# Counts and places of TensorE's filler products in a two-stream kernel set anew from one rule

**Profiler page.** The page is one execution under the profiler, slowest core; times in us unless marked ns, Lnnn a source line. Parts: engine busy times, 40 slices in busy tenths (PEclk is TensorE's granted clock), DMA queues, the critical chain, the costliest instruction groups (busy, mean ns, idle before and its releaser), DMA issues. The chain is left out here.

```text
span 1445.7 us, 28280 instructions
## 1 busy us (share of the span) xinstructions
PE 1288.7 (89%) x10866; PEld 777.4 (54%) x10866; DVE 945.8 (65%) x2923; ACT 724.3 (50%) x1245; POOL 439.5 (30%) x763
## 2 busy tenths in 40 slices
PE   6799888999889997899879998899988998889998
PEld 4554554446644565445654456544565445654456
DVE  6896477347973479734897448864498645874257
ACT  3166435744366444664446543475435753457443
POOL 1024101650026500264013630046300472017730
PEclk9899999999999999999999999999999999999999
DMA  3100001000020000100001000020010100011000
GB/s 121 44 2 2 8 23 37 9 9 14 10 52 2 9 18 13 45 1 9 22 9 45 2 9 23 1 52 2 8 30 1 45 1 1 1 52 45 2 2 16
DMA packets 37207, 28.85 MB, mean 20 GB/s; under 512 B 7960, under 2 KB 36304, under 8 KB 37072
## 3 DMA queue, kind: packets, MB, share of 16 engines
q1 hardware_dynamic: 37072, 27.04, 6.9%
HBM read 5.90 MB, written 2.10 MB: 6 GB/s over the span
## 5 line engine op out<-in xcount | busy, mean ns | idle before, releaser
L1009 DVE TENSOR_REDUCE left<-bank 128x4 f32<-128x512 f32 x280 | 184.6, 683 | 29.8 <-PE bank L1273 28.0
L860 ACT ACTIVATE right<-bank 128x512 f32<-128x512 f32 x280 | 158.5, 596 | 82.8 <-PE bank L1383 73.6
L816 ACT ACTIVATE left<-bank 128x512 f32<-128x512 f32 x280 | 160.3, 598 | 78.4 <-PE bank L1294 76.9
L730 POOL TENSOR_SCALAR_AFFINE_SELECT left<-left 128x512 f32<-128x512 f32 (+1 forms) x144 | 83.0, 591 | 330.1 <-ACT left L816 295.9
L1207 PE MATMUL bank<-right,pairs 128*128 128x512 f16 x588 | 158.0, 391 | 13.6 <-DVE right L1088 6.7
L750 POOL TENSOR_SCALAR right<-right 128x1024 f32<-128x1024 f32 x168 | 152.6, 908 | 14.7
L730 POOL TENSOR_SCALAR_AFFINE_SELECT right<-right 128x256 f32<-128x256 f32 (+1 forms) x240 | 99.4, 426 | 151.5 <-ACT right L860 141.9
L1271 PE MATMUL bank<-left 128*128 128x512 f16 (+1 forms) x448 | 118.2, 312 | 29.5 <-DVE left L1009 21.6
L1109 DVE SCALAR_TENSOR_TENSOR right<-bank,right 128x128 f32<-128x128 f32 x448 | 125.9, 343 | 11.8 <-PE bank L1359 6.8
L1409 PE MATMUL bank<-right 128*32 128x256 f32 (+3 forms) x1792 | 133.1, 435 | 0.0
L1359 PEld LDWEIGHTS bank<-ew,right 128*128 128x128 f32 x896 | 114.1, 191 | 27.7 <-DVE right L1098 13.0
(11 more groups left out here) (276 smaller groups left out, 2244.1 us busy)
## 6 DMA issues: line engine op xcount, KB each, us to landing
right<-right SPq DMA_DIRECT2D x168, 64.0 KB, 2.0
left<-left SPq DMA_DIRECT2D x168, 32.0 KB, 1.8
left<-x_dram SPq DMA_DIRECT2D x7, 256.0 KB, 2.9
out_dram<-right SPq DMA_DIRECT2D x7, 256.0 KB, 2.3
left<-left SPq DMA_DIRECT2D x24, 64.0 KB, 2.0
right<-right SPq DMA_DIRECT2D x24, 32.0 KB, 1.9
wo<-wo_dram SPq DMA_DIRECT2D x1, 512.0 KB, 3.8
ew<-ew_dram SPq DMA_DIRECT2D x1, 512.0 KB, 4.2
```

What stands on the lines that cost most here:

```text
L730: return pool.affine_select(out=v, in_=v, compare_op=ALU.is_ge, fill=fill, base=0, pattern=[[0, heads], [1, P]], channel_multiplier=-1)
L816: act.activation(h.probs[:, g % 2, u * S:(u + 1) * S], ps[:, :], ACT.Exp).then_inc(h.act, 1)
L860: act.activation(h.wts[:, p % 2, u * S:(u + 1) * S], ps[:, :], ACT.Square, bias=1.0, scale=FEAT ** -0.5).then_inc(h.act, 1)
L1009: dve.tensor_reduce(h.bmax[:, u * NT:(u + 1) * NT], ps[:, :].rearrange("p (b k) -> p b k", k=P), AX.X, ALU.max).then_inc(h.dve, 1)
```

**Old kernel.**

- median of 3 runs: 1447.62 us (1447.4 to 1450.02)
- span of the profiled execution: 1445.7 us
- TensorE matmul busy: 1288.7 us, 89%
- weight loads: 777.4 us, 54%
- VectorE: 945.8 us, 65%
- ScalarE: 724.3 us, 50%
- GpSimd: 439.5 us, 30%
- filler products (line 1184): 802 records, 107.4 us busy

**Reference program.**

```python
x = x + 0.5 * ffn0(layernorm(x))      # low rank 32, 512 hidden, gelu      ("low", "up0", "down0")
x = x + attn0(layernorm(x))           # 16 heads of 8, causal softmax       ("qkv0", "max", "shift", "exp", "pv0", "turn", "out0")
x = x + 0.5 * ffn0(layernorm(x))
x = x + 0.5 * moe(layernorm(x))       # shared experts and top 2 of 8       ("router", "gate", "expert")
x = x + attn1(layernorm(x))           # 16 heads, 2nd-order Taylor weights  ("qk1", "v1", "sq", "den", "num", "scale", "out1")
x = x + 0.5 * moe(layernorm(x))
```

**Modification.** The table of fillers is replaced. The key is (stream, turn, step), the value the number of fillers ahead of that step. In all there were 401 in 63 places and there are 378 in 78 places. The orders of all engines and everything else are as before.

```diff
--- before.py
+++ after.py
@@ -154,22 +154,26 @@
 }}
 
 WARM = {
-    ("A1", 0, "up0 1"): 6, ("A2", 0, "down0 0"): 8, ("A1", 0, "low 1"): 6, ("A2", 0, "out0"): 4,
-    ("A1", 0, "down0 2"): 4, ("A1", 1, "norm 0"): 19, ("A1", 1, "low 0"): 4, ("A2", 0, "down0 3"): 4,
-    ("A1", 1, "max 0"): 28, ("B2", 0, "split 2"): 2, ("B2", 0, "router 1"): 6, ("A1", 2, "exp 0"): 2,
-    ("B2", 1, "split 2"): 2, ("B2", 1, "router 1"): 4, ("B2", 2, "split 0"): 4, ("A1", 3, "up0 1"): 2,
-    ("A1", 3, "shift 0"): 2, ("B2", 2, "router 1"): 6, ("B2", 3, "split 0"): 8, ("A1", 4, "up0 1"): 2,
-    ("B2", 3, "scale 4"): 4, ("B2", 3, "router 1"): 6, ("B2", 4, "router 1"): 4, ("B2", 5, "split 0"): 15,
-    ("A1", 6, "down0 0"): 6, ("B2", 6, "split 0"): 16, ("A1", 0, "down0 0"): 3, ("A1", 0, "max 0"): 16,
-    ("A1", 0, "shift 0"): 12, ("A2", 0, "max 0"): 5, ("A1", 0, "exp 0"): 11, ("A2", 0, "norm 2"): 5,
-    ("A1", 1, "down0 0"): 3, ("A1", 1, "norm 1"): 3, ("B2", 0, "router 0"): 6, ("B2", 0, "scale 0"): 8,
-    ("B2", 0, "scale 4"): 5, ("A1", 2, "down0 0"): 5, ("A1", 2, "norm 1"): 7, ("A1", 2, "shift 0"): 6,
-    ("B2", 1, "scale 0"): 8, ("A1", 2, "norm 2"): 3, ("B2", 1, "scale 4"): 5, ("A1", 3, "down0 0"): 5,
-    ("A1", 3, "norm 1"): 7, ("B2", 2, "scale 0"): 8, ("B2", 2, "scale 4"): 6, ("A1", 4, "down0 0"): 5,
-    ("A1", 4, "norm 1"): 7, ("B2", 3, "scale 0"): 7, ("A1", 5, "down0 0"): 5, ("B2", 3, "split 2"): 4,
-    ("A1", 5, "norm 1"): 6, ("B2", 4, "split 0"): 5, ("B2", 4, "scale 0"): 10, ("B2", 4, "scale 4"): 6,
-    ("A1", 6, "norm 1"): 7, ("A1", 6, "shift 0"): 3, ("B2", 5, "scale 0"): 6, ("A1", 6, "down0 2"): 4,
-    ("B1", 0, "split 0"): 3, ("B2", 6, "split 1"): 7, ("B1", 0, "scale 0"): 5,
+    ("A1", 0, "low 0"): 2, ("A1", 0, "up0 0"): 1, ("A1", 0, "down0 0"): 4, ("A2", 0, "down0 1"): 1,
+    ("A1", 0, "norm 1"): 4, ("A1", 0, "qkv0"): 1, ("A2", 0, "norm 1"): 2, ("A2", 0, "qkv0"): 1,
+    ("A1", 0, "max 0"): 19, ("A1", 0, "shift 0"): 5, ("A2", 0, "max 0"): 9, ("A1", 0, "exp 0"): 14,
+    ("A1", 0, "low 1"): 1, ("A2", 0, "norm 2"): 6, ("A1", 0, "down0 2"): 4, ("A1", 0, "down0 3"): 1,
+    ("A2", 0, "low 1"): 1, ("A1", 1, "norm 0"): 17, ("A1", 1, "low 0"): 1, ("A1", 1, "up0 0"): 3,
+    ("A1", 1, "down0 0"): 4, ("A1", 1, "down0 1"): 1, ("A2", 0, "down0 3"): 1, ("A1", 1, "norm 1"): 4,
+    ("A1", 1, "qkv0"): 1, ("A1", 1, "max 0"): 30, ("B2", 0, "router 0"): 5, ("A1", 1, "shift 0"): 1,
+    ("A1", 1, "shift 1"): 2, ("B2", 0, "scale 0"): 8, ("A1", 1, "norm 2"): 1, ("B2", 0, "scale 4"): 5,
+    ("A1", 2, "down0 0"): 4, ("B2", 0, "router 1"): 4, ("A1", 2, "norm 1"): 7, ("B2", 1, "split 0"): 1,
+    ("A1", 2, "shift 0"): 5, ("A1", 2, "shift 1"): 2, ("B2", 1, "scale 0"): 8, ("A1", 2, "norm 2"): 1,
+    ("B2", 1, "scale 4"): 5, ("A1", 3, "down0 0"): 4, ("B2", 1, "router 1"): 4, ("A1", 3, "norm 1"): 7,
+    ("B2", 2, "split 0"): 6, ("B2", 2, "router 0"): 2, ("A1", 3, "shift 0"): 1, ("A1", 3, "shift 1"): 2,
+    ("B2", 2, "scale 0"): 8, ("B2", 2, "scale 4"): 5, ("A1", 4, "down0 0"): 4, ("B2", 2, "router 1"): 4,
+    ("A1", 4, "norm 1"): 7, ("B2", 3, "split 0"): 14, ("A1", 4, "shift 0"): 1, ("A1", 4, "shift 1"): 2,
+    ("B2", 3, "scale 0"): 8, ("B2", 3, "scale 4"): 5, ("A1", 5, "down0 0"): 4, ("B2", 3, "router 1"): 4,
+    ("A1", 5, "norm 1"): 7, ("B2", 4, "split 0"): 4, ("A1", 5, "shift 0"): 5, ("A1", 5, "shift 1"): 2,
+    ("B2", 4, "scale 0"): 8, ("A1", 5, "norm 2"): 1, ("B2", 4, "scale 4"): 5, ("A1", 6, "down0 0"): 4,
+    ("B2", 4, "router 1"): 4, ("A1", 6, "norm 1"): 7, ("B2", 5, "split 0"): 14, ("A1", 6, "shift 0"): 3,
+    ("A1", 6, "shift 1"): 2, ("B2", 5, "scale 0"): 6, ("A1", 6, "down0 2"): 4, ("A1", 6, "down0 3"): 1,
+    ("B2", 6, "split 0"): 10, ("B1", 0, "scale 0"): 2,
 }
 
 LOOP = {
```

**Effect.** New time over old: 0.9952, so close to no change.

| | before | after |
|---|---|---|
| median of 10 runs | 1449.86 us (1447.4 to 1451.94) | 1443.91 us (1439.49 to 1447.06) |
| ratio, 95% interval | | 0.9952 [0.9939, 0.9966] |
| the profiled execution | span 1445.7 us | time 1439.49, span 1437.5 us |

The changed kernel is 0.48% faster, some 6 to 7 us; the forecast was 1442 against 1447.6 us. The profiled execution of the changed kernel was its fastest, so its span is compared place by place and not as a whole.

The account below looks back on a forecast made before the run. The prediction took TensorE, 89% busy over the span, to bound the kernel. Its terms for tail, start and middle summed as 1447.6 - 3.0 - 1.3 - 1.2 = 1442.1 us, predicted as 1442 us, range 1436 to 1450.

Parts of the forecast that it names:

- the one on the clock: Near "shift 1", every turn: two added fillers come after the clock's fall has begun, so nothing gained or lost.
- 3.0 us for 19 fillers cut in the tail: B2's "split 0" and "split 1", B1's "split 0" and "scale 0": 19 fillers, 4.4 us, two thirds counted, 3.0 us.
- 1.2 us for 14 cut in the middle: At "split 2" and "router 1": fillers worth 3.3 us go; other engines' chains matter, so 1.2 us counted.
- A row of fillers with no idle time behind it ran past its data: Sign, on TensorE: fillers cost time only when issued after their data have come, shown by no idle time behind them.
- The start: A1's first "shift 0": 7 of 12 fillers go, 3.0 us at the low clock, of which 1.3 us counted.
- The strongest way to the other side: Full-clock stretches, as at "split 2", lose it with fewer fillers: 1452 us; chance of over 0.2% slower 0.20.
- Its five turns: Turns where fewer fillers, as at "split 2", would lose the full clock, at some 2 us each.
- The additions cost nothing: Fillers added across the table mostly land in idle time, so they were counted at no cost.

**Why the time came out as forecast, and for which reasons not.**

The main cause: two fillers ahead of the step "shift 1" of the softmax attention, in each of six turns, shorten the stretch at TensorE's lower clock that recurs there. The kernel before with only these twelve fillers added is 5.5 us faster (ratio 0.9962 [0.9950, 0.9975]), of a whole change that measured 0.9952 [0.9939, 0.9966]. In the traces of the three kernels that have these fillers, one trace each, no pass out of 18 has a stretch of 6.8 us at the lower clock near "shift 1"; in the five kernels that lack them it is 21 of 30. Inside such a stretch six matmuls of the expert layer take 2.76 us instead of 1.46, and the one pass that was read row by row became 1.45 us shorter.

**The step of the prediction that failed is the one on the clock.** It saw the fall of the clock near "shift 1" in every turn and said that two fillers that come after the fall has begun gain nothing. They do come after the fall, and they don't prevent it: of the 18 passes 14 still have 3.4 us at the lower level. But in the pass read closely they stand in 0.76 us of waiting inside the stretch, and the clock is back after 3.4 instead of 6.8 us. The prediction counted nothing for it. What it is worth depends on the rest of the table: 5.5 us when the twelve fillers are added alone to the kernel before, but 2.2 us (2.8 between the means) when they are taken out of the changed kernel.

**The prediction counted 3.0 us for 19 fillers cut in the tail and 1.2 us for 14 cut in the middle; neither showed.** "A row of fillers with no idle time behind it ran past its data" holds in the tail: the wait for VectorE that comes in their place is shorter than what was cut, 0.28 us after 6 fillers (1.4 us) and 0.77 us after 7 (1.6 us). It does not hold in the two places of the middle that were read: in turn 3, 4 fillers took 1.02 us and left a wait of 1.09 us in the changed kernel; in turn 1, with the cuts alone, 2 fillers left a wait of 0.52 us, and from the row ahead of them to the transposes behind them it was 1.58 us with and without them. That the time gained reaches the end is wrong in either case. With these cuts alone the kernel took 1449.97 against 1449.34 us (ratio 1.0001 [0.9987, 1.0015]). Two things ate it. In the tail the next waits took most: from 1260 us to the end VectorE's instructions gain only 0.6 us on those of the kernel before (7.6 us ahead of it at the start of that stretch, 8.2 at its end), and TensorE's waits for VectorE there add up to 8.1 us against 5.4. And the kernel with the cuts alone has a mean clock of 0.9755 against 0.9770, which goes with 1.6 us, a difference near its noise. At equal clock (counting 1.05 us for each 0.001 of mean clock, from a line fitted to 114 runs) the cuts gave an estimated 1.4 us, not 4.2.

**The start (1.3 us counted, for 7 fillers that ran past their data at the low clock) had the right mechanism, but its clock was left out.** Cutting 7 of 12 fillers ahead of the first "shift 0" brings the transposes forward from 60.54 to 57.88 us, and VectorE's work is then 1.6 us earlier than before. But with the new counts of the first sequences alone the kernel took 1450.02 us, no faster (1.0011 [0.9996, 1.0027]): its mean clock is 0.9742, the lowest of all kernels here. At equal clock it would be an estimated 1.7 us faster. Why the clock is lower in later turns, where this kernel is identical to before, isn't settled.

**The strongest way to the other side**, fewer fillers losing the clock, was real in the mean clock: the two parts above each lost some. It was sized at 10 us and showed as an estimated 1.6 and 2.9 us, and the fillers at "shift 1" more than paid for it: mean clock 0.9811 in the changed kernel against 0.9770. It did not show where the prediction put it: in the trace of the kernel with the cuts alone the granted clock is 1.00 around all three "split 2" steps that lost their fillers (turns 0, 1 and 3). Its five turns are also one too many: fillers go at "split 2" or at "router 1" in four.

**The additions cost nothing**, as said: all changes of the table but those at "shift 1", in the first sequences and the cuts, 44 places, gave 1.0006 [0.9989, 1.0023] alone. They also do nothing that could be measured; the three parts of the change without them gave 0.9953 [0.9936, 0.9970], the whole gain.

The forecast of 5.5 us came near the measured 6 to 7 us in good part by luck. Only the start's term was near its size at equal clock; those of the cuts were far too large. What each of these parts did gain was lost again with the clock when it stood alone, and the missing term at "shift 1" made up for it. An estimated split of the effect of the three parts together: 4.4 us with the clock and 2.9 us from fillers that no longer hold up real work. That the clock gives a gain is shown by adding the "shift 1" fillers alone. The second rests on runs compared at equal clock and on the 3.3 us (0.9977 [0.9961, 0.9993]) that stay when those fillers are taken out of the changed kernel; that this remainder is work no longer held up, and nothing else, is argued and not shown.

**What to carry to other kernels.**

A low-clock stretch is not lost once it has begun: look at what TensorE waits for inside it, since two fillers of about half a microsecond each there made one pass 1.45 us shorter. A filler that runs past its data looks like pure waste, but what cutting it is worth is set by the next wait of another engine and by what the clock does without it; here 33 cut fillers gave no gain in the total time (1449.97 against 1449.34 us). Where single runs of one kernel differ by 10 us, compare the mean granted clock of many runs beside their times before a gain is put down to a mechanism.

**What the runs showed of the hardware.**

The stretches at the lower clock within one kernel differ from run to run, and so does its time: the kernel before had runs from 1444.34 to 1454.52 us with mean clocks from 0.981 to 0.973. Over a kernel of 1447 us, 0.001 of mean clock is 2.9 us at half speed, and it went with 1.05 us of time, so a little over a third of such time reaches the end. Idle time ahead of the fall was the same 2.21 us in both close-ups; two fillers, together 1.06 us at the lower clock, placed after the fall, went with a return after 3.4 instead of 6.8 us. A lower mean clock need not lie where fillers were taken: the kernel with new counts in the first sequences alone has a mean clock of 0.9742 against 0.9770, and stretches of 6.8 us near "shift 1" in five later turns, where its fillers are those of the kernel before.
